# Filtered leaky ReLU with 2x up- and downsampling: up products of 32 rows and down products of 64x64

**Profile.** The page is one execution under the profiler, slowest core; times in us unless marked ns, Lnnn a source line. Parts: engine busy times, 40 slices in busy tenths (PEclk is TensorE's granted clock), DMA queues, the critical chain, the costliest instruction groups (busy, mean ns, idle before and its releaser), DMA issues.

```text
span 776.9 us, 42633 instructions; the slowest of 8 cores (770.1 to 776.9 us)
## 1 busy us (share of the span) xinstructions
PE 759.9 (98%) x18462; PEld 743.6 (96%) x18462; DVE 502.1 (65%) x673; ACT 529.2 (68%) x713; POOL 170.4 (22%) x151
## 2 busy tenths in 40 slices
PE   6969999999999999999999999999999999999998
PEld 5869999999999999999999999999999999999998
DVE  7726756756756756756756766756766766766764
ACT  3636766766766766766776776776776776776774
POOL 6212122122122122122122122122122122122120
PEclk9989999999999999999999999999999999999999
DMA  3624533443443443543543443443443443544312
GB/s 77 123 67 99 131 110 99 129 116 94 128 118 92 128 127 82 129 121 88 129 134 82 123 130 81 128 133 79 127 134 81 124 135 77 126 135 78 98 54 84
DMA packets 85698, 84.13 MB, mean 108 GB/s; under 512 B 3925, under 2 KB 85654, under 8 KB 85654
## 3 DMA queue, kind: packets, MB, share of 16 engines
q1 hardware_dynamic: 85424, 83.56, 40.9%
q10 hardware_dynamic: 230, 0.14, 0.1%
HBM read 49.92 MB, written 33.76 MB: 108 GB/s over the span
## 4 chain that ended last, share of the span: by engine, by line
PE 95%; issue 2%; DMA 1%; DVE 1%; ACT 0%; SPq 0%; DVEq 0%; ACTq 0%
PE p_ps L662 32%; PE y_ps L593 32%; PE y_ps L662 16%; PE a_ps L593 8%; PE p_ps L593 8%; DMA up_band_raw<-up_band_dram 0%; DMA up_band_dram<-zeros 0%; DMA up_band_dram<-in_up_filter_dram 0%; DVE x_sum L489 0%; PE a_ps L777 0%; DVE z L526 0%; DVE z L521 0%; PE p_ps L757 0%; SPq L230 0%; ACT a_sb L373 0%
## 5 line engine op out<-in xcount | busy, mean ns | idle before, releaser
L526 DVE SCALAR_TENSOR_TENSOR z<-z 128x1024 f32<-128x1024 f32 x319 | 311.5, 1012 | 45.4 <-PE p_ps L593 36.8
L341 POOL TENSOR_TENSOR x_sum<-x_raw,f_sb 128x512 f32<-128x512 f32 x124 | 154.8, 1270 | 574.7 <-DVE f_sb L512 574.7
L593 PE MATMUL y_ps<-up_band,a_sb 64*128 64x133 f32 (+1 forms) x4096 | 267.0, 280 | 5.3 <-issue 3.0
L593 PEld LDWEIGHTS y_ps<-up_band,a_sb 64*128 64x128 f32 x4096 | 248.6, 188 | 10.4 <-issue 5.9
L379 ACT ACTIVATE z<-y_ps 128x1024 f32<-128x1024 f32 x192 | 189.7, 1023 | 71.3 <-PE y_ps L593 71.3
L521 DVE TENSOR_SCALAR z<-y_ps 128x1024 f32<-128x1024 f32 x64 | 78.4, 1224 | 207.8 <-PE y_ps L593 207.8
L662 PE MATMUL y_ps<-down_band,z 128*64 128x67 f32 x4032 | 132.5, 224 | 3.1 <-issue 3.1
L662 PE MATMUL p_ps<-down_band,p_rows 128*64 128x67 f32 x4032 | 134.1, 225 | 0.2 <-ACT a_sb L373 0.2
L662 PEld LDWEIGHTS p_ps<-down_band,p_rows 128*64 128x64 f32 x4032 | 125.3, 137 | 8.2 <-issue 0.4
L662 PE MATMUL p_ps<-down_band,z 128*64 128x67 f32 x4032 | 130.9, 223 | 0.0
L662 PEld LDWEIGHTS y_ps<-down_band,z 128*64 128x64 f32 x4032 | 127.0, 138 | 3.4 <-issue 3.4
(11 more groups left out here) (68 smaller groups left out, 116.6 us busy)
## 6 DMA issues: line engine op xcount, KB each, us to landing
x_raw<-in_x_dram SPq DMA_DIRECT2D x63, 512.0 KB, 4.2
out_dram<-o_out SPq DMA_DIRECT2D x63, 512.0 KB, 6.0
f_rows<-trig_dram SPq DMA_DIRECT2D x62, 256.0 KB, 5.5
x_raw<-in_x_dram SPq DMA_DIRECT2D x2, 256.0 KB, 3.0
out_dram<-o_out SPq DMA_DIRECT2D x1, 256.0 KB, 2.2
trig_dram<-trig SPq DMA_DIRECT2D x1, 128.0 KB, 2.8
out_dram<-o_out ACTq DMA_DIRECT2D x1, 128.0 KB, 1.8
out_dram<-o_out SPq DMA_DIRECT2D x1, 128.0 KB, 2.0
```

The source lines that it names most:

```text
L341: nc.gpsimd.tensor_tensor(x_sum[m % SUMS][:, :, :], x_raw[c % X_BUFFERS][:, n, :, :], f_sb[c % 2][:, :, :], ALU.add).then_inc(x_summed[n], 1)
L526: return nc.vector.scalar_tensor_tensor(banks, banks, SLOPE, banks, ALU.mult, ALU.max)
L593: return nc.tensor.matmul(bank[:, lo:hi], data[rows, g // 2, cols], up_band[rows, start:start + hi - lo], start=first, stop=True, skip_gro ...
```

**Timings so far.**

| what | before |
|---|---|
| time, median of 3 | 777.21 us |
| profiled execution | 778.5 us, its slowest core's span 776.9 us |
| cores' spans | 770.1 to 776.9 us, granted clock 0.993 to 0.998 |
| busy over the span | PE 98%, PEld 96%, ACT 68%, DVE 65%, POOL 22% |
| busy in the 600 us from 100 to 700 us | PE 599.80, PEld 589.67, ACT 425.13, DVE 394.25 us |
| chain that ended last | PE 95%, issue 2%, DMA 1%, DVE 1% |
| one step of the loop (two images) | 11.61 us |

**Reference program.**

```python
lin = jnp.einsum('oc,chw->ohw', W, coord) + b[:, None, None]
x = x + jnp.sin(lin)[None]                     # x: (2, 512, 256, 256) float32
out = x + bias[None, :, None, None]
out = _sep_upfirdn(out, up_filter * 2, up=2, down=1, pad=(6, 5))
out = jax.nn.leaky_relu(out, 0.2) * np.sqrt(2.0)
out = _sep_upfirdn(out, down_filter, up=1, down=2, pad=(5, 5))
# _sep_upfirdn: zero-stuff, pad, correlate with 12 taps and subsample, first along rows, then along columns
```

**Patch.** Up stages: groups of 32 rows by 128 columns, four side by side, in four rounds over four banks (two banks of each of two images in the row stage, four banks of one image in the column stage); in each round every bank gets another quarter of the rows. Down stages: products of 64 rows by 64 columns, four side by side, two rounds over two banks, which swap the halves of the rows in the second. Each round waits for the end of the round before it. The down columns of both images are one stage now and go to `a_ps`, whose copies have semaphores of their own for even and odd images; and the signals that a bank is made come at the end of the last round.

```diff
@@ -24,12 +24,19 @@
-    GROUPS = H // HALF
+
+    QUARTER = P // 4
+    QUARTERS = P // QUARTER
     UPW = 138
-    UP_SPAN = [(max(0, P * g - 5), min(UP, P * g + 133), max(0, P * g - 5) + 5 - P * g) for g in range(GROUPS)]
+    UP_SPAN = [(max(0, HALF * g - 5), min(UP, HALF * g + 69), max(0, HALF * g - 5) + 5 - HALF * (g - g % 2))
+               for g in range(H // QUARTER)]
     DNW = 72
     DN_SPAN = [(max(0, HALF * k - 3), min(H, HALF * k + 67), max(0, HALF * k - 3) + 4 - HALF * k) for k in range(UT)]
+
+
+    DN_PART = [(max(0, HALF // 2 * k - 3), min(H, HALF // 2 * k + 35), max(0, HALF // 2 * k - 3) + 4 - HALF * (k // 2))
+               for k in range(2 * UT)]
     SLOPE = 0.2
     GAIN = math.sqrt(2.0)
@@ -152,7 +159,7 @@
         x_summed = [sem(f"x_summed{i}") for i in range(2)]
         a_half = [sem(f"a_half{i}") for i in range(2)]
         a_made = sem("a_made")
-        a_copied = sem("a_copied")
+        a_copied = [sem(f"a_copied{i}") for i in range(2)]
         y_half = [sem(f"y_half{i}") for i in range(2)]
         y_made = sem("y_made")
         y_first_moved = sem("y_first_moved")
@@ -161,6 +168,8 @@
         odd_first_seen = sem("odd_first_seen")
         even_half_done = sem("even_half_done")
         z_made = [sem(f"z_made{i}") for i in range(2)]
+        cols_half = sem("cols_half")
+        rows_half = [sem(f"rows_half{i}") for i in range(2)]
         p_made = sem("p_made")
         p_copied = sem("p_copied")
         o_made = sem("o_made")
@@ -189,7 +198,7 @@
         def o_bank(m):
-            bank = p_ps[:, m % 2, :] if m < IMAGES - 2 else y_ps[:, 2, :]
+            bank = a_ps[:, m % 2, :] if m < IMAGES - 2 else y_ps[:, 2, :]
             return bank.rearrange("p (t h) -> p t h", t=2)
         def a_banks(m):
@@ -370,7 +379,7 @@
                 act.wait_ge(a_made, m + 1)
                 reached(act, y_made, 2 * (m - 3))
-                nc.scalar.copy(a_sb[m % 4][:, :, :], a_banks(m)[:, :, :]).then_inc(a_copied, 1)
+                nc.scalar.copy(a_sb[m % 4][:, :, :], a_banks(m)[:, :, :]).then_inc(a_copied[m % 2], 1)
             def move_y(m, i, moved):
@@ -587,20 +596,28 @@
-            def up_product(bank, data, g, cols, first):
-                lo, hi, start = UP_SPAN[g]
-                rows = slice(g % 2 * HALF, g % 2 * HALF + HALF)
-                return nc.tensor.matmul(bank[:, lo:hi], data[rows, g // 2, cols], up_band[rows, start:start + hi - lo],
-                                        start=first, stop=True, skip_group_check=True)
-
-            def up_round(even, odd, data, even_cols, odd_cols, first, used=()):
-
-
-                for g in range(GROUPS):
-                    bank, cols = (even, even_cols) if g % 2 == 0 else (odd, odd_cols)
-                    last = up_product(bank, data, g, cols, first and g < 2)
-                    if g < len(used):
-                        last.then_inc(used[g][0], -used[g][1])
+            def up_product(bank, data, q, t, cols, first):
+                lo, hi, start = UP_SPAN[QUARTERS * t + q]
+                rows = slice(q * QUARTER, q * QUARTER + QUARTER)
+                return nc.tensor.matmul(bank[:, lo:hi], data[rows, t, cols], up_band[rows, start:start + hi - lo],
+                                        start=first, stop=True, skip_group_check=True, tile_position=(q * QUARTER, 0))
+
+            def up_round(parts, r, used=(), made=None):
+
+
+
+
+                order = [(b - r) % QUARTERS for b in range(QUARTERS)]
+                at = 0
+                for t in range(HT):
+                    for b, q in enumerate(order):
+                        bank, data, cols = parts[b]
+                        last = up_product(bank, data, q, t, cols, r == 0 and t == 0)
+                        if at < len(used):
+                            last.then_inc(used[at][0], -used[at][1])
+                        at += 1
+                        if made and t == HT - 1 and b % 2:
+                            last.then_inc(made, 1)
                 return last
             def cols_of(i):
@@ -609,48 +626,73 @@
-            def up_rows_first(m, used=()):
-                pe.wait_ge(x_summed[m % 2], 1)
-                banks = a_banks(m)
-                up_round(banks[:, 0, :], banks[:, 1, :], x_sum[m % SUMS], cols_of(0), cols_of(1), True,
-                         ((x_summed[m % 2], 1), *used)).then_inc(a_half[m % 2], 1)
-
-            def up_rows_second(m, used=()):
-                pe.wait_ge(a_half[m % 2], 1)
-                banks = a_banks(m)
-                up_round(banks[:, 1, :], banks[:, 0, :], x_sum[m % SUMS], cols_of(1), cols_of(0), False,
-                         ((a_half[m % 2], 1), *used)).then_inc(a_made, 1)
-
             def up_rows_pair(m, p_there=True, y_there=True):
-                up_rows_first(m)
+                parts = [(a_banks(m + n)[:, i, :], x_sum[(m + n) % SUMS], cols_of(i)) for n in range(2) for i in range(2)]
+                used = []
+                for n in range(2):
+                    pe.wait_ge(x_summed[n], 1)
+                    used.append((x_summed[n], 1))
                 if p_there:
                     pe.wait_ge(p_copied, 2)
-                up_rows_first(m + 1, ((p_copied, 2),) if p_there else ())
-                up_rows_second(m)
+                    used.append((p_copied, 2))
+                up_round(parts, 0, used).then_inc(a_half[0], 1)
+                pe.wait_ge(a_half[0], 1)
+                up_round(parts, 1, [(a_half[0], 1)]).then_inc(a_half[1], 1)
+                pe.wait_ge(a_half[1], 1)
+                up_round(parts, 2, [(a_half[1], 1)]).then_inc(a_half[0], 1)
+                pe.wait_ge(a_half[0], 1)
+                used = [(a_half[0], 1)]
                 if y_there:
                     pe.wait_ge(y_first_moved, 1)
-                up_rows_second(m + 1, ((y_first_moved, 1),) if y_there else ())
-
-            def up_cols(m, first_free, second_free, used=()):
-
-
-                data = a_sb[m % 4]
-                for pair, free in enumerate((first_free, second_free)):
-                    i, j = 2 * pair, 2 * pair + 1
-                    if free:
-                        pe.wait_ge(*free)
-                        used = (free, *used)
-                    up_round(y_ps[:, i, :], y_ps[:, j, :], data, cols_of(i), cols_of(j), True,
-                             used).then_inc(y_half[pair], 1)
-                    used = ()
-                for pair in range(2):
-                    i, j = 2 * pair, 2 * pair + 1
-                    pe.wait_ge(y_half[pair], 1)
-                    up_round(y_ps[:, j, :], y_ps[:, i, :], data, cols_of(j), cols_of(i), False,
-                             ((y_half[pair], 1),)).then_inc(y_made, 1)
+                    used.append((y_first_moved, 1))
+                up_round(parts, 3, used, a_made)
+
+            def up_cols(m, free):
+
+
+                parts = [(y_ps[:, i, :], a_sb[m % 4], cols_of(i)) for i in range(UT)]
+                for s, count in free:
+                    pe.wait_ge(s, count)
+                up_round(parts, 0, free).then_inc(y_half[0], 1)
+                pe.wait_ge(y_half[0], 1)
+                up_round(parts, 1, [(y_half[0], 1)]).then_inc(y_half[1], 1)
+                pe.wait_ge(y_half[1], 1)
+                up_round(parts, 2, [(y_half[1], 1)]).then_inc(y_half[0], 1)
+                pe.wait_ge(y_half[0], 1)
+                up_round(parts, 3, [(y_half[0], 1)], y_made)
+
+            def down_round(parts, r, used=(), made=None):
+
+
+
+
+                at = 0
+                for k in range(UT):
+                    for j in range(HT):
+                        for half in range(2):
+                            for b, (bank, data, tiles) in enumerate(parts):
+                                u = (b + r) % 2
+                                lo, hi, start = DN_PART[2 * k + u]
+                                rows = slice(u * HALF, u * HALF + HALF)
+                                col = tiles[j] * P + half * HALF
+                                last = nc.tensor.matmul(bank[half * HALF:(half + 1) * HALF, j, lo:hi],
+                                                        data[rows, k, col:col + HALF], down_band[rows, start:start + hi - lo],
+                                                        start=r == 0 and k == 0 and j == 0, stop=True,
+                                                        skip_group_check=True, tile_position=(u * HALF, half * HALF))
+                                if at < len(used):
+                                    last.then_inc(used[at][0], -used[at][1])
+                                at += 1
+                                if made and k == UT - 1 and j == HT - 1 and half == 1:
+                                    last.then_inc(made, 1)
+                return last
+
+            def down_both(parts, done, used, made):
+                down_round(parts, 0, used).then_inc(done, 1)
+                pe.wait_ge(done, 1)
+                down_round(parts, 1, ((done, 1),), made)
```

(50 more changed lines are left out.)

**Forecast.** TensorE was taken to bound the kernel at 11.61 us a step; records of 12.3 us and waits of 3.6 us made 15.9, +4.3 over 63 steps, +270 us: 1040 us, range 760 to 1380.

**Effect.** Slower: a run takes 141.4% more time than it did.

The changed kernel takes 1880.43 us (median of 4 runs, 1869.66 to 1884.25) against 777.88 us: 2.414 times as long, 95% interval 2.402 to 2.426. No copy and no transfer got slower; every other engine has the same busy time as before to within 2%, in a span that is 1,100 us longer.

The account below looks back on a forecast made before the run.

Parts of the forecast that it names:

- spacing of the records: TensorE's up and down stages: 28 ns an up record, 18 a down record, 5.4 + 6.9 = 12.3 us a step.
- Waits between rounds: TensorE, rounds adding to the same bank from other rows: 12 waits a step, about 0.3 us each, 3.6 us.
- The rival named in the prediction: TensorE's loads hide wholly behind streams: 16 and 9 ns a record, about 620 us; any gain over 0.2% got 0.20.

**Why the prediction missed: a clock that was not in the sum.**

The direction was right, the size was not: 1040 us forecast, 760 to 1380 as the range, 1880 measured.

- **The main cause, missing from the sum: the clock.** The step of the prediction that failed is its spacing of the records, 28 ns up and 18 ns down, taken at the full clock that the profile before showed (0.993 to 0.998): after the change, at the lower level, they came every 55 and 27 ns. TensorE got 1.2 GHz in place of 2.4 for 77 to 94% of the run, core by core (0.53 to 0.62 on average). With nearly all waits between rounds removed, and a loop half as long, which has no stalls, the same products took 1365.85 us at 0.51; with nothing else changed but twice as many columns streamed by each product, they took 851.62 us at 0.98 to 1.00. So at least 514 us of the 1,103 us lost are the clock's own, and since each wait and each round is longer at the lower level, part of the rest too. An estimate of the changed kernel at a full clock and without stalls: 12 up rounds of 0.855 us, 384 down records at 15 ns and 3 waits of 0.4 us, 17.2 us a step instead of 11.6, some 1130 us. That would have been inside the range.
- **What pulls it down.** Halving the columns did not halve the time of a product, since each still needs a full load of weights. In the full-clock stretch after the change four loads and four products of the up stages take 111 ns, 28 ns a record. I estimate that a stream of some 73 columns fills about 60 ns of it, from the kernel before, where about 135 columns had 116 ns (two tiles, 58 ns a record). So the array waits for weights about half the time, while the profile calls the run without waits and stalls 99% busy. With twice the columns beside the same loads, nearly all the added ones zeros, the busy row read 95% and the clock 0.98 to 1.00. With old down products beside the new up products the clock rose in the down stages and fell in the up stages, 0.68 to 0.70 on average. The Trainium skill says ("TensorE: Matmul & The Clock Gate", section "What's actually happening") that the gate goes by how busy the engine has been recently; if busy is read from the profile's busy row, the trace does not agree, with 0.51 at 99% busy beside 0.98 at 95%.
- **Spacing of the records: right at the full clock alone.** 28 ns up and 18 ns down were taken from the difference between a load of 128 and one of 64 columns. Measured at the full clock: 28 and 15 ns. Loads of four tiles do run side by side. At the lower clock they are 55 and 27 ns. The Trainium skill ("TensorE: Matmul & The Clock Gate", section "LDWEIGHTS (loading the stationary operand)") has a load take its columns over 1.2, in ns, whatever the rows: by that, an estimate of 107 ns for 128 columns. The 111 ns for a tile at the full clock agree; at the lower clock the trace has twice that, 4 x 55 ns, and the measurement decides.
- **Waits between rounds: right in kind, too small.** 12 of 0.3 us a step were forecast. At the full clock an up round of 16 records takes 0.855 us, of which 16 x 28 ns are records: 0.41 us a wait. Without them the changed kernel took 1577.51 us, 303 us less, 0.40 us for each of 12 in 63 steps, though at a clock of 0.51 to 0.52. With the loop half as long the slowest cores lost 287 us to the waits (1653.08 against 1365.85 us).
- **Missing too: stalls of the long loop.** A turn of the loop has twice the instructions, and the kernel then fetches its program over and over: 347 packets in place of 9. Without waits, and at the same clock, a loop of half the length took 1365.85 us in place of 1577.51, 212 us less; with the waits it was 227 us less; and the old products in a loop of double the length took 989.38 us in place of 779.66, 210 us more. So the length of the loop brings the stalls, and not the form of the product. That the sums are alike is chance: the first two have 31 turns, 7 us each, the last 15 turns, 14 us each, part of which is a lower clock after a long stall (TensorE was busy for 820.5 us in place of 759.9). Why the standing still itself differs, 6 us a turn against 10, is open. The Trainium skill ("Runtime: NRT & Kernel Launch", section "Instruction fetch mechanics") gives TensorE's instruction memory as 2,048 instructions. A turn has a load and a product for each of 576 records before (1,152) and of 1,152 after (2,304), so by that figure, as an estimate, the loop stopped fitting; the trace agrees, with no pause of over 0.7 us before and 65 after. The Trainium skill says in the same section that fetching is mostly hidden, but that a branch whose target is not at hand stalls. In the trace 31 of the pauses, 118.8 us, came in up columns, nearly all at the start of a turn, and 34, 56.2 us, in down rows.

The shares, each from one pair of runs: 777 us before; 852 us with the new tiles, twice the products and streams as wide as before, without waits and stalls; 514 us more where the streams are thin and the clock at its lower level; 212 us more with the long loop; 303 us more with the waits: 1880 us. Taken in another order the last two are 287 us for the waits and 227 us for the loop.

The rival named in the prediction, loads hidden wholly behind streams and 620 us, is refuted by the 111 ns that a tile took for a record at the full clock, nearly twice the 60 ns of its stream.

**What to carry to other kernels.**

Before splitting a product into smaller tiles, compare its stream with its load of weights. Here the loads set the pace, and the split by itself gained nothing: at the full clock twice the up records at 28 ns take as long as the old ones at 58 ns, and twice the down records at 15 ns as long as those at 30 ns. And with the array waiting for weights about half the time TensorE lost half its clock, which costs more than anything saved. Before pricing such a change by rows, ask whether it leaves the engine streaming as much per microsecond as now; if not, price it at the lower clock too. And when a change multiplies the instructions in a loop body, look at the instruction queue of the page: a body that is fetched again in every turn cost 7 to 14 us a turn here, and a shorter turn gave it back.

**What the runs showed that was not expected.**

- A busy row of 99% with a granted clock of 0.51 for all of a 1,360 us run, and one of 95% with 0.99. The busy row says nothing of the clock.
- Taking waits away lowered the clock. With the waits between rounds the clock rose now and then in the down stages (0.53 to 0.62 on average, long loop), without them it hardly ever did (0.51 to 0.52). Why pauses help is open.
- Cores that run the same program parted by 180 us. With the waits and a loop half as long, two or three of the eight cores had a rise of the clock in nearly every step and took some 1470 us at 0.66, the others had one in about every third step and took some 1640 us at 0.55.
- Four tiles of 64 x 64 keep a spacing of 15 ns a record in float32 at the full clock, half of what any row before showed.
- Doubling the columns streamed, nearly all the added ones zeros, made a kernel 1.6 times as fast (1365.85 to 851.62 us).
